# Routing of the sorted experts: group turns one ahead of the distances, and one-hot rows compared batch by batch from 16 bit numbers

**Profiler page.** How to read it: one execution, slowest core, us unless ns; L and a number is a source line. 1 busy time by engine, 2 the same in 40 slices (tenths; PEclk the granted TensorE clock), 3 DMA queues, 4 the chain that set the end, 5 groups by cost and what they waited for, 6 DMA issues and landing times. The chain is left out here.

```text
span 1037.7 us, 23141 instructions
## 1 busy us (share of the span) xinstructions
PE 937.1 (90%) x7535; PEld 791.0 (76%) x7535; DVE 722.5 (70%) x2172; ACT 516.8 (50%) x1496; POOL 469.4 (45%) x654
## 2 busy tenths in 40 slices
PE   1999999999999679995899999999999983499997
PEld 1888888888888459893789899988989972256664
DVE  1689999999998476673567667776766665545453
ACT  1788888888888266761344433334443413111211
POOL 6576776777674275773122122213312222344532
PEclk9999999999999689996999999999999995599999
DMA  9201001000100042213600003400000007211110
GB/s 265 93 19 35 18 19 35 19 19 21 33 2 3 1 137 84 74 64 90 192 1 2 1 1 119 119 2 19 19 1 2 1 3 285 102 37 40 40 35 8
DMA packets 41058, 53.42 MB, mean 51 GB/s; under 512 B 6047, under 2 KB 37008, under 8 KB 40946
## 3 DMA queue, kind: packets, MB, share of 16 engines
q1 hardware_dynamic: 38930, 47.35, 14.6%
q0 software_dynamic: 2016, 4.64, 1.6%
HBM read 48.28 MB, written 4.62 MB: 51 GB/s over the span
## 5 line engine op out<-in xcount | busy, mean ns | idle before, releaser
L508 ACT ACTIVATE cx<-cT,nmax 112x375 f32<-112x375 f32 x256 | 153.3, 601 | 10.5 <-DVE nmax L635 7.6
L627 DVE CUSTOM_DVE_ANT_0 cT<-ps,maskf 112x375 f32<-112x375 f32 x256 | 128.0, 541 | 10.5 <-PE ps L309 9.6
L322 PE MATMUL pt<-ident,cx 112*125 112x112 f32 x768 | 122.5, 283 | 3.3 <-DVE eT L643 1.5
L1924 POOL TENSOR_TENSOR tr<-hT,wihT 128x448 f32<-128x448 f32 x24 | 28.1, 1171 | 211.1 <-ACT wihT L1631 211.1
L322 PEld LDWEIGHTS pt<-ident,cx 112*125 112x125 f32 x768 | 100.7, 187 | 26.4 <-issue 17.4
L1604 ACT ACTIVATE e<-pc,nb,kr 125x112 f32<-125x112 f32 x144 | 62.2, 442 | 54.1 <-DVE nb L1712 54.1
L2091 PE MATMUL e_ph<-e_up,e_xT 128*128 x168 | 80.6, 604 | 1.7 <-DVE e_xT L2306 1.7
L1150 DVE SCALAR_TENSOR_TENSOR x_ext<-py,gates,x_ext 112x256 f32<-112x256 f32 (+1 forms) x128 | 52.8, 477 | 27.1 <-PE py L1068 25.9
L1474 PEld LDWEIGHTS pc<-qT,cT 128*125 128x125 f32 x576 | 68.2, 189 | 3.3 <-ACT e L1604 1.2
L1485 PE MATMUL pu<-cx,e 125*112 125x257 f32 x288 | 70.4, 381 | 0.0
L1474 PE MATMUL pc<-qT,cT 128*125 128x112 f32 x576 | 68.5, 272 | 1.3 <-ACT e L1604 1.0
(11 more groups left out here) (331 smaller groups left out, 2709.2 us busy)
## 6 DMA issues: line engine op xcount, KB each, us to landing
e_up<-in_up_dram SPq DMA_DIRECT2D x8, 1024.0 KB, 14.3
ctxT<-in_ctxT_dram SPq DMA_DIRECT2D x16, 375.0 KB, 3.0
rows<-in_ctx_dram SPq DMA_DIRECT2D x16, 375.0 KB
cx<-in_ctx_dram SPq DMA_DIRECT2D x48, 125.0 KB
cT<-in_ctxT_dram SPq DMA_DIRECT2D x16, 375.0 KB
down<-in_down_dram SPq DMA_DIRECT2D x8, 512.0 KB, 7.3
down<-in_w_dram SPq DMA_DIRECT2D x2, 1024.0 KB, 12.0
x_rows<-x_ext SPq DMA_DIRECT2D x4, 455.0 KB, 3.6
```

What stands on the lines that cost most here:

```text
L322: m = pe.transpose(pt[:KP, j % 2, kt * S:(kt + 1) * S], ex[:, i % RING, kt * KP:(kt + 1) * KP], ident[:S, :S])
L508: act.activation(ex[:, i % RING, :], sm[:, i % RING, :], ACT.Exp, bias=nmax[par][:, i % H:i % H + 1], accum_out=esum[par][:, h:h + 1]).the ...
L627: dve.tensor_tensor_reduce(sm[:, i % RING, :], ps[:S, j, 0:KEYS], maskf[par][:], 1.0, -3.4028234e38, ALU.mult, ALU.max, mx[par][:, i % H:i ...
```

**Starting point.**

| what | value |
|---|---|
| median of 3 runs | 1038.12 us (1037.97 to 1041.14) |
| profiled execution, its own time | 1039.72 us |
| its span in the trace | 1037.7 us |
| TensorE busy | 937.1 us (90%) |
| VectorE busy | 722.5 us (70%) |
| ScalarE busy | 516.8 us (50%) |
| GpSimd busy | 469.4 us (45%) |
| largest lines in the chain that ended last | TensorE e_ph L2091 7%, e_py L2112 4% of the span |

**Reference program.**

```python
def _L1_ffn_ref(x, scale, centroids, up_w, down_w):      # x: layernorm of the residual stream
    skip = x
    xn = x * (scale * rsqrt(mean(x * x) + 1e-6))
    # distance to 8 centroids; the nearest one's expert takes the token
    ids = argmin(sum(xn**2)[..., None] + sum(centroids**2) - 2.0 * (xn @ centroids.T), axis=-1)
    out = zeros_like(x)
    for e in range(8):
        a, g = split(xn @ up_w[e], 2, axis=-1)           # 256 -> 2 x 512
        y = (a * silu(g)) @ down_w[e]                    # 512 -> 256
        out = where((ids == e)[..., None], y, out)
    return out + skip
x = x + _L1_ffn_ref(_layernorm(x), scale, centroids, up_w, down_w)
```

**Patch.** The scale row gets a semaphore of its own (sc_in), and VectorE's normalisation waits for it alone; the centroids' squares are taken after the fourth batch, and TensorE waits for the centroids ahead of its first distances. TensorE turns group g before it takes the dot products of group g - 1, and turns back the products of group g - 2 behind them; ScalarE copies up group g before the products of group g - 1. The one-hot rows are compared with 16 instructions, each of 112 x 128 with one number per partition, from an iota in bf16, where 4 instructions of 112 x 512 compared two broadcast f32 operands. The expert numbers use the semaphore chosen in place of texp_up.

```diff
--- before.py
+++ after.py
@@ -1993,7 +1993,7 @@
     rank_e = sb("rank_e", [S, E1])
     less = sb("less", [S, E1, E1])
     tj = sb("tj", [S, MT, E1])
-    iotan, big = sb("iotan", [S, P]), sb("big", [S, MT])
+    iotan, big = sb("iotan", [S, P], BF16), sb("big", [S, MT])
     ids1, idhl = sb("ids1", [S, B]), sb("idhl", [S, 2, B])
     xl, xn = sb("xl", [S, 2, D]), sb("xn4", [S, 2, GB, D])
     sq, nx = sb("sq4", [S, 2, D]), sb("nx", [S, B])
@@ -2021,11 +2021,11 @@
     ph = psum("ph4", [P, 2, 2, 512])
     pt, pz, py, pk = (psum(n, [P, 512]) for n in ("pt4", "pz4", "py4", "pk4"))
 
-    s_in, u_in, made = sem("s_in"), sem("u_in"), sem("made")
+    s_in, sc_in, u_in, made = sem("s_in"), sem("sc_in"), sem("u_in"), sem("made")
     lnd, nrm, nxd, t_pe, t_up, dotd, dt_up, backd = (
         sem(n) for n in ("lnd", "nrm", "nxd", "t_pe", "t_up", "dotd", "dt_up", "backd"))
-    v, r_pe, chosen, oh_up, tiled, onp_up, idt_up, listed, texp_up = (
-        sem(n) for n in ("v", "r_pe", "chosen", "oh_up", "tiled", "onp_up", "idt_up", "listed", "texp_up"))
+    v, r_pe, chosen, oh_up, tiled, onp_up, idt_up, listed = (
+        sem(n) for n in ("v", "r_pe", "chosen", "oh_up", "tiled", "onp_up", "idt_up", "listed"))
     x_in = [sem(f"x_in{q}") for q in range(XR)]
     y_out = [sem(f"y_out{q}") for q in range(YR)]
     res_up, up_a, up_g, thd, half_up, gated, z_pe, z_up, y_pe, y_up = (
@@ -2039,7 +2039,7 @@
 
     @block.sync
     def _(sp):
-        sp.dma_start(scale[:], a["scale"].to_broadcast([P, D])).then_inc(s_in, 16)
+        sp.dma_start(scale[:], a["scale"].to_broadcast([P, D])).then_inc(sc_in, 16)
         sp.wait_ge(made, 1)
         sp.dma_start(cT1[:, :, 0:E1], a["centT"].rearrange("(c p) e -> p c e", p=P)).then_inc(s_in, 16)
         for e in range(E1):
@@ -2063,6 +2063,8 @@
             pe.wait_ge(t_up, DC * (g + 1))
             if g:
                 pe.wait_ge(dt_up, g)
+            else:
+                pe.wait_ge(s_in, 16)
             for c in range(DC):
                 for i in range(GB):
                     m = pe.matmul(pt[i * HP:(i + 1) * HP, 0:S], cT1[:, c, :], xnT[:, g % 2, c, i * S:(i + 1) * S],
@@ -2115,15 +2117,19 @@
         def expert(j):
             return pe.value_load(texp_i[0:1, j:j + 1], min_val=0, max_val=E1 - 1)
 
-        pe.wait_ge(made, 4)
-        pe.wait_ge(v, 1)
-        for c in range(DC):
-            m = pe.matmul(pz[:S, 0:E1], onesf[:, :], csq[:, c, :], start=(c == 0), stop=(c == DC - 1))
-        m.then_inc(r_pe, 1)
-        for g in range(NG):
-            turn_group(g)
-            dots(g)
-            turn_dots(g)
+        for g in range(NG + 2):
+            if g < NG:
+                turn_group(g)
+            if 0 <= g - 1 < NG:
+                dots(g - 1)
+            if g == 1:
+                pe.wait_ge(made, 4)
+                pe.wait_ge(v, 1)
+                for c in range(DC):
+                    m = pe.matmul(pz[:S, 0:E1], onesf[:, :], csq[:, c, :], start=(c == 0), stop=(c == DC - 1))
+                m.then_inc(r_pe, 1)
+            if g >= 2:
+                turn_dots(g - 2)
 
         pe.wait_ge(chosen, 1)
         pe.matmul(pz[:S, 0:BE], onesb[:, :], ohb[:].rearrange("s b e -> s (b e)"), start=True, stop=True).then_inc(r_pe, 1)
@@ -2140,7 +2146,7 @@
             m = pe.matmul(pt[:, 0:2 * MT], onP[:, b, :], idT[:, b].rearrange("s h t -> s (h t)"), start=(b == 0), stop=(b == B - 1))
         m.then_inc(r_pe, 1)
 
-        pe.wait_ge(texp_up, 1)
+        pe.wait_ge(chosen, 2)
         turn_x(0)
         pe.wait_ge(u_in, 16 * E1)
         pe.wait_ge(t["down_in"].sem, 16 * E1)
@@ -2192,11 +2198,13 @@
                 act.wait_ge(y_pe, j - 1)
             act.activation(uT[:, j % 2].rearrange("p f s -> p (f s)"), pz[:, :], ACT.Copy).then_inc(z_up, 1)
 
-        for g in range(NG):
-            for i in range(GB):
-                squares(GB * g + i)
-            group_up(g)
-            dots_up(g)
+        for g in range(NG + 1):
+            if g < NG:
+                for i in range(GB):
+                    squares(GB * g + i)
+                group_up(g)
+            if g:
+                dots_up(g - 1)
         act.wait_ge(chosen, 1)
         act.activation(oh[:], ohb[:], ACT.Copy).then_inc(oh_up, 1)
         for j in range(MT):
@@ -2226,10 +2234,12 @@
             dve.scalar_tensor_tensor(out=xn[:, g % 2, i, :], in0=xl[:, b % 2, :], scalar=x_ext[:, b, D + 2:D + 3], in1=scale[:S, :],
                                      op0=ALU.mult, op1=ALU.mult).then_inc(nrm, 1)
 
-        dve.wait_ge(s_in, 32)
-        then(dve.tensor_tensor(csq[:], cT1[:, :, 0:E1], cT1[:, :, 0:E1], ALU.mult))
+        dve.wait_ge(sc_in, 16)
         for b in range(B):
             norm(b)
+            if b == GB - 1:
+                dve.wait_ge(s_in, 16)
+                then(dve.tensor_tensor(csq[:], cT1[:, :, 0:E1], cT1[:, :, 0:E1], ALU.mult))
         dve.wait_ge(made, 13)
         then(dve.tensor_scalar(idhl[:, 1, :], ids1[:], -7.5, ID_BIG, ALU.add, ALU.add))
         then(dve.tensor_scalar(idhl[:, 0, :], idhl[:, 1, :], ID_BIG, None, ALU.subtract))
@@ -2269,16 +2279,16 @@
                           ALU.is_equal).then_inc(idt_up, 1)
         then(dve.scalar_tensor_tensor(out=negp[:], in0=t1[:], scalar=TILE_BIG, in1=place[:], op0=ALU.subtract, op1=ALU.subtract))
         for g in range(NG):
-            at = slice(g * GB, (g + 1) * GB)
-            dve.tensor_tensor(onP[:, at, :], negp[:, at].unsqueeze(2).to_broadcast([S, GB, P]),
-                              iotan[:, :].unsqueeze(1).to_broadcast([S, GB, P]), ALU.is_equal).then_inc(onp_up, 1)
+            for b in range(g * GB, (g + 1) * GB):
+                m = dve.tensor_scalar(onP[:, b, :], iotan[:, :], negp[:, b:b + 1], None, ALU.is_equal)
+            m.then_inc(onp_up, 1)
         then(dve.tensor_tensor(end[:], start[:], tb[:], ALU.add))
         dve.wait_ge(r_pe, 4)
         then(dve.tensor_reduce(ids[:], pt[:, 0:2 * MT].rearrange("p (h t) -> p t h", h=2), AX.X, ALU.add))
         dve.tensor_scalar(from_i[:], ids[:], 1.0, 0.0, ALU.subtract, ALU.max).then_inc(listed, 1)
         then(dve.tensor_tensor(passed[:], end[:, :].unsqueeze(1).to_broadcast([S, MT, E1]), tj[:], ALU.is_le))
         then(dve.tensor_reduce(texp[:], passed[:], AX.X, ALU.add))
-        dve.tensor_scalar(texp_i[:], texp[:], float(E1 - 1), None, ALU.min).then_inc(texp_up, 1)
+        dve.tensor_scalar(texp_i[:], texp[:], float(E1 - 1), None, ALU.min).then_inc(chosen, 1)
         then(dve.tensor_scalar(miss[:], ids[:], 0.0, float(2 * B * S), ALU.is_equal, ALU.mult))
         dve.scalar_tensor_tensor(out=to_i[:], in0=ids[:], scalar=-1.0, in1=miss[:], op0=ALU.add, op1=ALU.add).then_inc(listed, 1)
 
```

**Effect.** Run time stayed within half a per cent, down by 0.36%.

| | before | after |
|---|---|---|
| median | 1039.15 us (1036.6 to 1047.44, 15 runs) | 1035.39 us (1033.03 to 1036.71, 15 runs) |
| profiled execution, its own time | 1039.72 us | 1035.39 us |
| its span | 1037.7 us | 1033.5 us |

The ratio is 0.9964 with a 95% interval of 0.9951 to 0.9976: the kernel became 3.8 us faster.

The account below looks back on a forecast made before the run. No engine was taken as full at the head of phase 4: TensorE, VectorE and ScalarE wait for each other in a loop. 1038.1 - 4.7 - 0.5 = 1032.9 us; predicted 1033.0, 8 in 10 between 1030.3 and 1035.8.

Parts of the forecast that it names:

- start: Head of phase 4: scale row lands 4.5 us after issue, at about 866.4, so VectorE's norms begin 2.2 us earlier.
- loop: Four groups of phase 4: VectorE's norms set the pace, distances at about 884.3 us; 4.7 us saved together with the start.
- one-hot rows: After the distances: 16 compares at 0.12 us, 1.9 us in all, so GpSimd's idT ends last; 0.5 us saved.
- TensorE's clock: Head of phase 4: granted clock stays 0.50 through the stretch and rises only in the first tile.
- sum over the rows: Loop: 13.5 us of norms, 0.25 of squares, then 0.7, 1.0, 0.3, 1.0 and 1.1 us to the distances.
- clock of the tiles: First tile: the clock's rise there was expected to move with the work, so time saved earlier is kept.

**Why the prediction was right in its direction and too high in its gain.**

The forecast was 1033.0 us from 1038.1, 5.2 us less (4.7 from start and loop, 0.5 from the one-hot rows), with a range of 1030.3 to 1035.8. Measured was 1035.39 us against 1039.15, a ratio of 0.9964 (0.9951 to 0.9976), 3.8 us less.

**Main cause.** Before, each group's turn (its transpose on TensorE), copy, dot products, their copy and the turn back followed each other in one chain over TensorE and ScalarE, at a granted clock of 0.50. A group took 4.38 us, from this copy of the turned group to the one at 885.99 us:

```profile
881.61 0.98 ACT L2173 ACTIVATE e_xnT<-e_ph 128x448 f32<-128x448 f32 x2 [0.45 <-PE e_ph L2059]
```

VectorE normalised a group in 3.4 us and had finished its norms at 882.26 us, 6.7 us ahead of the distances. Turning group g ahead of the distances of group g - 1 hides the hand-overs, so VectorE's norms set the pace: in the kernel after, the copies of two groups start 3.37 us apart (875.61 and 878.98), and the distances come 3.2 us behind the last norm. From the first norm to the distances took 20.3 us before and 16.99 after. With the new order alone on the kernel before it took 17.6 us, at a granted clock of 0.50 still: the order itself is worth 2.7 us of the 3.3. That kernel ran at 1036.8 us against 1038.42 (ratio 0.9983, 0.9967 to 0.9999). The rest came with TensorE's clock. With TensorE's sum of the centroids' squares also moved into the loop, the clock rose in the profiled execution (0.92 from 880 to 882 us), the stretch took 16.79 us, and the kernel ran at 1034.69 us against 1038.45, 3.8 us less, as much as the whole change. The sum's place by itself saved nothing: where it stood in the loop and the clock stayed at 0.50, the stretch took 17.8 us, 0.2 of it VectorE's squares.

**The loop, right.** The forecast was that VectorE would set the pace, with the distances 17.9 us after the first norm (884.3 less 866.4), 13.8 for the norms and squares and 4.1 behind them. An execution of the new loop that stayed at 0.50 (the whole change, with the numbers of the compares in f32) took 17.8 us, 13.8 and 4.0, so the sum over the rows was good.

**The start, wrong.** The step "the scale row lands 4.5 us after its issue, 2.2 us earlier than the centroids" failed. In the kernel before, two transfers in flight raised one semaphore, and the landing was read from a count that both fed. In the five kernels where they share it the profile has the scale row landing after 3.8 to 4.6 us; in the three where the row has a semaphore of its own it lands after 5.7 to 6.5 us, 6.5 in the kernel after, 0.2 us ahead of the centroids. VectorE's first instruction of the phase came 6.55 us after the row's issue before and 6.53 after. Of the 0.23 us saved up to the first norm, 0.21 are the centroids' squares, which no longer stand ahead of it, and they come back behind the fourth norm. With the new start and without the new order the kernel ran at 1038.74 us against 1038.42, no gain; there the sum of squares stands between TensorE's groups and makes the stretch to the distances 0.75 us longer. The Trainium skill, DMA: Bandwidth & Descriptors, section Why a DMA increments its semaphore by 16 and not by 1, says that when two transfers in flight share a semaphore, completions of the second can fill the first one's count; the traces agree (4.5 and 4.2 us shared, 6.5 and 6.1 us alone).

**The one-hot rows, wrong.** The step "16 compares of 0.12 us, 1.9 us in all, so idT ends last, 0.5 us saved" failed twice. First, the compare was sized too low. Nothing in the trace of before stood behind the 0.12 us: even VectorE's instructions on 112 x 16 numbers in that stretch lasted 0.17 us. A compare takes 0.241 us, and TensorE gets four of them every 0.65 us (its matmuls of the last groups start at 892.72, 893.37 and 894.02), 0.16 us each, 2.6 us for 16. Four f32 rows in one instruction took 0.68 us where GpSimd was still, 0.17 us a row. Second, the hold went the other way. While GpSimd multiplies, VectorE is held: the first compare lasted 0.84 us, to 890.98, where GpSimd's first product of 0.755 us ended at about 890.93, and the second, beside the second product, lasted 0.79 us. These two make up the other 1.2 us of the rows. GpSimd's pair of products fell from 2.43 us to 1.47, and the 16 compares took 3.83 us in place of 3.61, so the rows end last, as they did before, and not idT. With the compares changed alone the list came 4.30 us after the rows' start in place of 4.10, and the kernel ran at 1040.09 us against 1038.42, ratio 1.0012 (0.9999 to 1.0026). So by the traces this part costs 0.2 us. The Trainium skill, SBUF — State Buffer, section Who interferes with whom, has VectorE in its two-port modes, which tensor_scalar can enter, share a port pair with GpSimd: whoever issues first holds it for the whole instruction, and the other stands still. The trace agrees that one stands still (0.84 and 0.79 against 0.241 us); which issued first it does not show, as the recorded starts are 0.03 us apart (890.14 and 890.17). The Trainium skill, VectorE: DVE Perf Modes, section The perf-mode tier table, gives tensor_scalar four elements a cycle in bf16 and two in f32; at that page's 0.96 GHz that is an estimate of 33 ns between the two for 128 elements, and the runs show 32 (273 ns from f32 numbers and 241 ns from bf16).

**TensorE's clock, missed.** The forecast held it at 0.50 until the first tile. In the profiled execution of the whole change it was 0.94 from 880 to 885 us, which cut the end of the loop by 0.8 us (16.99 against 17.8 where the clock stayed) and the counting behind it by 0.3 (5.32 against 5.66). The clock of the tiles moved with the work, as forecast.

The terms are then, forecast and measured: start 2.2 and 0.2, loop 2.5 and 3.3 (2.7 from the order, less the 0.2 of the squares now in it, and 0.8 from the clock), behind the distances 0 and 0.3, one-hot rows 0.5 and -0.2. That the time fell inside the range is in part luck: start and rows together were 2.7 us too high, and the unforeseen clock gave 1.1 us back. Without it these terms leave 2.5 us, about 1036.6 us from 1039.15 (an estimate), outside the range.

**Open.** What decides whether the clock rises in the loop. In the two profiled executions where it rose, the whole change and the order with the sum, TensorE had no gap from 876 to 880 us; with the order alone it was idle for 0.26 us of these 4 and the clock stayed. But the whole change with f32 numbers had three stretches of 2 us without a gap (872 to 878 us) and no rise. The sum's place may make the rise likelier, which is not shown: there is one profiled execution of each kernel. The mean clock of a whole execution does not tell. It was 0.956 for the whole change with the rise and 0.956 for this f32 execution without it, which had more clock in phases that are the same in all kernels. So how often the rise comes is not known either, nor what the order is worth in a kernel whose clock is full there: with extra matmuls ahead of the old order, the one period with the clock mostly up was 3.78 us in place of 4.38.

**What to carry to other kernels.**

Where each group passes to and fro between two engines and a third could feed them faster, put the next group's first step ahead of this group's last ones in both engines' streams; the gain is the difference of the two periods, here 4.38 less 3.4 us for each of the three groups after the first at half clock, of which 2.7 us were measured. Before a wait is split off for an early transfer, make sure that its landing was read from a semaphore that no other transfer raises. Splitting a broadcast compare into small ones pays only if the smaller ones beat the same work per row, with their fixed cost and with whatever GpSimd is doing beside them.

**What the runs showed of the hardware that was not expected.**

- Two GpSimd products beside 16 small compares took 0.755 us each; beside the four large two-input compares they took 1.2 us each. VectorE paid in both cases: two small compares lasted 0.84 and 0.79 us in place of 0.241, and two large ones 1.24 us each in place of 0.68.
- 20 extra matmuls on an idle TensorE, ahead of the old order of turns, raised the clock for the first group only: it was 1.00 until 872 us and 0.50 from 874, after TensorE had been busy for 0.98 and 0.84 us in the two stretches of 2 us before 872.
- From the issue of the scale row to VectorE's first norm it took 6.53 us in the whole change and 5.72 in its f32 variant (859.14 to 864.86), with the same code between the two. A difference of half a microsecond in such a wait, seen in one profile, need be no effect of a change.
- The mean granted clock of a whole execution was 0.956 both with and without the rise in this loop (16.99 and 17.8 us from first norm to distances).
